# Graph attention over gathered edges: three buffers of slot masks and left factors, maxima of the next batch made within the current one, weights kept in PSUM

## The edit

`in_row_t` and `left` get three buffers. The masks and left factors of the next batch are made after the first and second group of the current one. The right factors of the next batch are copied by ScalarE after group 1, transposed by TensorE before the sums of group 2, and its maxima are taken by VectorE after the messages of group 3; TensorE spreads the left factors and turns the maxima before the sums of group 3. VectorE does the messages of a group ahead of adding the sums of the batch before. A copy of the weights of VectorE's two tiles in each group goes to free columns of `ps_sum` in PSUM, and the products read it there. The indices of the next batch are staged one step earlier. The number of matmuls, transposes and gathers stays.

```diff
--- before.py
+++ after.py
@@ -975,9 +975,9 @@
             rows = sb(s2, "rows", [P, RING, BT, RW])
             breaks = sb(s2, "lane_breaks", [LANES, RING, G + 1])
             ranks = sb(s2, "ranks", [P, SW], BF16)
-            in_row_t = sb(s2, "in_row_t", [P, SW], BF16)
+            in_row_t = sb(s2, "in_row_t", [P, RING, SW], BF16)
             in_row = keys[:].rearrange("p (t r) -> p t r", r=P)
-            left = sb(s2, "left", [P, GP, 3 * HEADS], BF16)
+            left = sb(s2, "left", [P, RING, GP, 3 * HEADS], BF16)
             in_group = sb(s2, "in_group", [P, G])
             hr_kept = sb(s2, "hr_kept", [P, GT, HEADS, GP])
             left_slot = sb(s2, "left_slot", [P, BT, HEADS])
@@ -999,11 +999,12 @@
             ps_turned = pb(s2, "ps_turned", [P, G], BF16)
             so_far = ps_hr[0:LANES, :]
             ps_sum = pb(s2, "ps_sum", [P, GP, 512])
+            weights = ps_sum[:, :, 320:320 + VT * HEADS].rearrange("p g (k h) -> p g k h", k=VT)
             ps_left = ps_left_bank[:, 0:BT * 3 * HEADS].rearrange("p (t q h) -> p t q h", t=BT, h=HEADS)
             ps_top = ps_top_bank[:].rearrange("p (k l) -> p k l", k=GT)[:, :, 0:LANES].rearrange("p k (h g) -> p k h g", h=HEADS)
             names = ([f"indices_staged{u}" for u in range(RING)] + [f"gathered{u}" for u in range(RING)] + [f"breaks_in{u}" for u in range(RING)] +
                      ["ranks_in", "in_row_t_made", "left_copied", "hr_copied", "hr_turned", "so_far_made", "in_group_made", "left_spread", "top_turned", "slot_chain2",
-                      "below_made", "extras_made", "exp_made", "acc_cleared", "in_row_turned", "in_row_kept", "messages_made", "last_messages_made", "summed", "row_chain", "delta_made",
+                      "below_made", "extras_made", "exp_made", "weights_kept", "acc_cleared", "in_row_turned", "in_row_kept", "messages_made", "last_messages_made", "summed", "row_chain", "delta_made",
                       "scale_made", "carried", "part_made", "acc_added", "ready"])
             S = {n: sem(n) for n in names}
             block = s2.enter_context(nc.Block())
@@ -1025,16 +1026,25 @@
             def exists(n):
                 return not isinstance(n, int) or 0 <= n < NP
 
+            def following(i, u):
+                return (i, u + 1) if u + 1 < RING else (i + 1, 0)
+
             def heads_of(u):
                 return rows[:, u, :, 0:TW].rearrange("p t (h c) -> p t h c", h=HEADS)
 
             @block.sync
             def _(sp):
+                def stage(i, u):
+                    wait(sp, f"gathered{u}", i * 16 * BT)
+                    sp.sem_inc(waits_passed, 1)
+                    sp.dma_start(indices[:, u, :], columns[:, bass.ds(i * RING + u, 1), :].rearrange("p a k -> p (a k)")).then_inc(S[f"indices_staged{u}"], 16)
+
+                stage(0, 0)
+
                 def step(i, u):
                     n = i * RING + u
-                    wait(sp, f"gathered{u}", i * 16 * BT)
-                    sp.sem_inc(waits_passed, 1)
-                    sp.dma_start(indices[:, u, :], columns[:, bass.ds(n, 1), :].rearrange("p a k -> p (a k)")).then_inc(S[f"indices_staged{u}"], 16)
+                    if exists(n + 1):
+                        stage(*following(i, u))
                     wait(sp, "in_group_made", n - RING + 1)
                     sp.sem_inc(waits_passed, 1)
                     sp.dma_start(breaks[:, u, 0:G], breaks_kept[bass.ds(n, 1), :, :].rearrange("a h (g t) -> (a h g) t", g=GP)).then_inc(S[f"breaks_in{u}"], 16)
@@ -1061,14 +1071,16 @@
                     wait(act, "acc_added", n * GP * HEADS)
                     act.activation(scale[:], delta[:], ACT.Exp).then_inc(S["scale_made"], 1)
 
+                def keep_hr(i, u):
+                    wait(act, f"gathered{u}", (i + 1) * 16 * BT)
+                    wait(act, "hr_turned", i * RING + u)
+                    act.activation(hr_kept[:].rearrange("p k h g -> p g k h"), heads_of(u)[:, :, :, HD].rearrange("p (g k) h -> p g k h", g=GP), ACT.Copy).then_inc(S["hr_copied"], 1)
+
+                keep_hr(0, 0)
+
                 def step(i, u):
                     n = i * RING + u
                     heads = heads_of(u)
-                    wait(act, f"gathered{u}", (i + 1) * 16 * BT)
-                    wait(act, "hr_turned", n)
-                    act.activation(hr_kept[:].rearrange("p k h g -> p g k h"), heads[:, :, :, HD].rearrange("p (g k) h -> p g k h", g=GP), ACT.Copy).then_inc(S["hr_copied"], 1)
-                    if exists(n - 1):
-                        scales(n - 1)
                     wait(act, "below_made", n + 1)
                     act.activation(heads[:, :, :, HD], below[:], ACT.Exp).then_inc(S["exp_made"], 1)
                     wait(act, "exp_made", n + 1)
@@ -1076,11 +1088,15 @@
                         wait(act, "in_row_turned", n * GP + g + 1)
                         wait(act, "summed", (n - 1) * GP + g + 1)
                         act.activation(in_row[:, g * GT:(g + 1) * GT, :].rearrange("p k r -> p (k r)"), ps_turned[:], ACT.Copy).then_inc(S["in_row_kept"], 1)
+                        if g == 0 and exists(n - 1):
+                            scales(n - 1)
                         for k in range(VT, GT):
                             t = g * GT + k
                             for h in range(HEADS):
                                 act.activation(heads[:, t, h, 0:HD], heads[:, t, h, 0:HD], ACT.Copy,
                                                scale=heads[:, t, h, HD:HP]).then_inc(S["last_messages_made"], 1)
+                        if g == 1 and exists(n + 1):
+                            keep_hr(*following(i, u))
                 turns(act, step)
                 scales(NP - 1)
 
@@ -1098,17 +1114,17 @@
                 def block_number(g):
                     return dve.value_load(block_of[0:1, bass.ds(g, 1)], min_val=0, max_val=NT - 1)
 
-                def row_masks(n):
+                def row_masks(n, u):
                     wait(dve, "ranks_in", n * 16 + 16)
-                    wait(dve, "left_spread", n)
-                    wait(dve, "in_row_turned", n * GP)
-                    dve.tensor_scalar(in_row_t[:], ranks[:], iota_p[:], None, ALU.is_equal).then_inc(S["in_row_t_made"], 1)
-
-                def copy_left(n, g):
+                    wait(dve, "left_spread", n - RING + 1)
+                    wait(dve, "in_row_turned", (n - RING + 1) * GP)
+                    dve.tensor_scalar(in_row_t[:, u, :], ranks[:], iota_p[:], None, ALU.is_equal).then_inc(S["in_row_t_made"], 1)
+
+                def copy_left(n, u, g):
                     b = block_number(n * GP + g)
                     if g == 0:
-                        wait(dve, "left_spread", n)
-                    dve.tensor_copy(left[:, g, :], left_parts[:, bass.ds(b, 1), :, :].rearrange("p a q h -> p (a q h)")).then_inc(S["left_copied"], 1)
+                        wait(dve, "left_spread", n - RING + 1)
+                    dve.tensor_copy(left[:, u, g, :], left_parts[:, bass.ds(b, 1), :, :].rearrange("p a q h -> p (a q h)")).then_inc(S["left_copied"], 1)
 
                 def group_maxima(i, n, u):
                     wait(dve, "hr_turned", n + 1)
@@ -1177,32 +1193,42 @@
                         a = acc[:, bass.ds(b, 1), h * HP:(h + 1) * HP].rearrange("p a c -> p (a c)")
                         dve.scalar_tensor_tensor(a, a, scale[:, 0, h, g:g + 1], part[:, g % 2, h, :], ALU.mult, ALU.add).then_inc(S["acc_added"], 1)
 
+                def keep_weights(n, u):
+                    wait(dve, "exp_made", n + 1)
+                    dve.tensor_copy(weights, heads_of(u)[:, :, :, HD].rearrange("p (g k) h -> p g k h", g=GP)[:, :, 0:VT, :]).then_inc(S["weights_kept"], 1)
+
                 def messages(n, u, g):
                     heads = heads_of(u)
                     if g == 0:
-                        wait(dve, "exp_made", n + 1)
+                        wait(dve, "weights_kept", n + 1)
                     t = g * GT
                     dve.tensor_tensor(heads[:, t:t + VT, :, 0:HD], heads[:, t:t + VT, :, 0:HD],
-                                      heads[:, t:t + VT, :, HD:HP].broadcast_to([P, VT, HEADS, HD]), ALU.mult).then_inc(S["messages_made"], 1)
+                                      weights[:, g].unsqueeze(3).broadcast_to([P, VT, HEADS, HD]), ALU.mult).then_inc(S["messages_made"], 1)
 
                 def step(i, u):
                     n = i * RING + u
-                    group_maxima(i, n, u)
+                    slot_steps(n, u)
                     if exists(n - 1):
                         row_steps(n - 1)
-                    slot_steps(n, u)
+                    keep_weights(n, u)
+                    j, w = following(i, u)
                     for g in range(GP):
+                        messages(n, u, g)
+                        if g == GP - 1 and exists(n + 1):
+                            group_maxima(j, n + 1, w)
                         if exists(n - 1):
                             add_sums(n - 1, g)
```

(55 more changed lines are left out.)

## The computation

```python
h = (x @ W).reshape(n, NHEAD, OUT_FEATS)          # 6250 nodes, 4 heads, 64 features
h_l = (a_l * h).sum(-1)
h_r = (a_r * h).sum(-1)
e = h_l[row] + h_r[col]
e = jnp.where(e > 0, e, ALPHA * e)
m = jax.ops.segment_max(e, row, num_segments=n)
m = jnp.where(jnp.isfinite(m), m, 0.0)
ex = jnp.exp(e - m[row])
denom = jax.ops.segment_sum(ex, row, num_segments=n)
att = ex / (denom[row] + 1e-16)
msg = att[:, :, None] * h[col]
out = jax.ops.segment_sum(msg, row, num_segments=n)
```

## The kernel as it stood

| | |
|---|---|
| time, median of 3 | 4349.92 us (4349.77 to 4352.87) |
| profiled execution | 4351.1 us, span 4349.3 us |
| busy over the span | PE 2554.7, DVE 3092.3, ACT 1980.1, POOL 2099.0 us |

### Its profile

One profiled execution on the slowest core, in us unless ns is written; L12 is line 12 of the kernel. 1 busy time (PEld: TensorE's weight loads), 2 busy tenths in 40 slices (PEclk: granted clock), 3 DMA queues, 4 the chain that ended last, 5 costly groups with the idle time before them and its releaser, 6 DMA issues. The chain is left out here.

```text
span 4349.3 us, 68500 instructions
## 1 busy us (share of the span) xinstructions
PE 2554.7 (59%) x15059; PEld 2018.6 (46%) x15059; DVE 3092.3 (71%) x8003; ACT 1980.1 (46%) x6009; POOL 2099.0 (48%) x2038
## 2 busy tenths in 40 slices
PE   0011157453666666666666666666666437999996
PEld 0011124232444444444444444444444337999996
DVE  7998987746666666666666666666666756888885
ACT  3000012252554555445554455554545445777774
POOL 0000000005777777777777777777777271222221
PEclk9975578676777777777777777777777558999998
DMA  2000000004444444444444444444444236777775
GB/s 74 0 0 0 0 29 28 15 0 135 130 131 131 129 129 127 134 128 129 127 127 132 128 129 128 128 132 129 127 129 128 76 139 191 211 209 217 210 210 163
DMA packets 257521, 502.29 MB, mean 115 GB/s; under 512 B 57260, under 2 KB 163574, under 8 KB 256704
## 3 DMA queue, kind: packets, MB, share of 16 engines
q0 software_dynamic: 107616, 268.44, 23.0%
q1 hardware_dynamic: 140896, 222.28, 16.0%
q10 hardware_dynamic: 8960, 11.04, 0.8%
HBM read 452.74 MB, written 54.33 MB: 117 GB/s over the span
## 5 line engine op out<-in xcount | busy, mean ns | idle before, releaser
L1054 POOL DMA_INDIRECT rows<-table,indices x1808 | 1808.4, 1000 | 1557.9 <-DMA indices<-columns 1008.4
L1250 PE MATMUL ps_sum<-rows,keys 128*128 128x265 f32 x3616 | 1122.5, 462 | 248.8 <-ACT rows L1082 243.7
L1250 PEld LDWEIGHTS ps_sum<-rows,keys 128*128 128x128 f32 x3616 | 781.4, 228 | 486.9 <-ACT rows L1082 213.2
L1082 ACT ACTIVATE rows<-rows 128x64 f32<-128x64 f32 x3616 | 908.1, 338 | 0.0
L1117 DVE TENSOR_TENSOR_SCAN ps_hr<-lane_breaks,ps_hr 16x512 f32<-16x512 f32 x113 | 137.5, 1217 | 473.2 <-PE ps_hr L1226 468.2
L1178 DVE SCALAR_TENSOR_TENSOR acc<-acc,scale,part 128x65 f32 x1808 | 399.5, 283 | 66.5 <-DVE part L1171 17.8
L1675 POOL DMA_INDIRECT sums<-acc,token_i x112 | 179.4, 1601 | 552.0 <-DVE acc L1750 525.3
L1238 PE MATMUL ps_turned<-identb,in_row_t 128*128 128x128 bf16 x1808 | 232.3, 269 | 290.1 <-DVE rows L1140 209.2
L1078 ACT ACTIVATE keys<-ps_turned 128x512 f32<-128x512 bf16 x452 | 265.4, 587 | 264.0 <-PE ps_turned L1238 263.3
L1171 DVE TENSOR_TENSOR part<-ps_sum,scale 128x260 f32<-128x260 f32 x452 | 193.8, 429 | 240.0 <-issue 238.7
L1238 PEld LDWEIGHTS ps_turned<-identb,in_row_t 128*128 128x128 bf16 x1808 | 154.7, 118 | 408.4 <-DVE rows L1140 169.5
(11 more groups left out here) (346 smaller groups left out, 3951.9 us busy)
## 6 DMA issues: line engine op xcount, KB each, us to landing
acc<-in_L_ffn_W_dram SPq DMA_DIRECT2D x112, 1024.0 KB, 5.5
ranks<-ranks_kept SPq DMA_DIRECT2D x113, 512.0 KB
rows<-table,indices POOLq DMA_INDIRECT x1808
acc<-in_slots SPq DMA_DIRECT2D x56, 258.0 KB
table<-acc ACTq DMA_DIRECT2D x49, 130.0 KB, 1.9
X<-in_x_dram SPq DMA_DIRECT2D x6, 1024.0 KB
breaks_kept<-breaks SPq DMA_DIRECT2D x4, 1024.0 KB, 7.1
lane_breaks<-breaks_kept SPq DMA_DIRECT2D x113, 32.0 KB
```

The lines of the kernel that those rows point to most:

```text
L1054: pool.indirect_dma_start(rows[:, u, t, 0:TW], None, table, bass.IndirectOffsetOnAxis(indices[:, u, t:t + 1], 0)).then_inc(S[f"gathered{u} ...
L1082: act.activation(heads[:, t, h, 0:HD], heads[:, t, h, 0:HD], ACT.Copy, scale=heads[:, t, h, HD:HP]).then_inc(S["last_messages_made"], 1)
L1250: ins = pe.matmul(ps_sum[:, g, 0:TW + HEADS + 1], in_row[:, g * GT + k, :], rows[:, u, g * GT + k, 0:TW + HEADS + 1], start=(k == 0), stop ...
```

## A guess before measuring

The prediction took GpSimd's gather issue to bound the edge stage: 16 x (0.95 + 0.30) + 0.3 = 20.3 us a batch, 0.55 us less, times 113 is 62 us off. It forecast 4288 us, between 4262 and 4328.

## On the chip

The kernel now needs 1.2% less time.

| | before | after |
|---|---|---|
| time, median | 4350.78 us (4 runs) | 4299.01 us (4 runs) |
| ratio | | 0.9882 (0.9870 to 0.9895) |
| span of the profiled execution | 4349.3 us | 4296.8 us |
| GpSimd busy | 2099.0 us | 2043.4 us |

A forecast was written before the change was run, and what follows sets the result against it.

The forecast's parts named there:

- GpSimd as the bound: Edge stage: GpSimd, issuing 1808 gathers, sets the pace at 20.87 us a batch, idling only 0.30 us before each gather.
- The product of two SBUF tiles holds up a gather: Edge stage: gathers issued during VectorE's 0.69 us message product are lengthened; weights read from PSUM remove that delay.
- Earlier maxima and three buffers are no lever of their own: Edge stage: they shorten a loop that, once shorter, waits for GpSimd; no separate gain was counted.
- all 62 us: Edge stage: the whole forecast gain, 0.55 us a batch times 113, from shorter gather issues.
- The 4.3 us for which VectorE waited at its scan: Edge stage: VectorE's 4.32 us wait for transposed right factors, blamed on gathers that had landed late.
- The size of the sum: Edge stage: 16 x (0.95 + 0.30) + 0.3 = 20.3 us a batch, 0.55 us less, 62 us in all.
- The delay of all gathers: Edge stage: mean issue 1.00 us against 0.95 undisturbed, about 0.8 us a batch, 90 us in all.
- The undisturbed issue with its gap: Edge stage, GpSimd: 0.95 us for an undisturbed gather issue plus 0.30 us idle ahead of it.
- What the mask comparison and the copies still cost: Edge stage: delay left to gathers after the change, 0.2 to 0.4 us a batch; the sum used 0.3.
- The way to a slower kernel, a compute loop of 21.3 us: Edge stage: longer VectorE chain and early gather waits close a loop above GpSimd's 20.87; 4400 us, chance of slower 0.06.

## Review

### Why the prediction was right in time and wrong in one step

The main cause of the outcome: a gather's issue on GpSimd sets the pace of the edge stage, and it became shorter, 969 ns on the mean instead of 1000, because VectorE's product no longer takes both inputs from SBUF; and the new order shortened the loop of the compute engines, so that the shorter issue could be used. The whole change took 51.8 us off (4299.01 against 4350.78 us). Both parts were needed: the operand in PSUM alone gave nothing (4347.8 us), and the new order alone was 15 us slower (4366.1 us).

- **GpSimd as the bound: right.** After its first wait its idle time was the 0.30 us ahead of each of 1808 gathers, before and after. 16 gathers of 0.969 + 0.304 us make 20.37 us, and the measured batch took 20.38 us (first scan to first scan of the next batch).
- **The product of two SBUF tiles holds up a gather: right, and shown.** In the changed kernel, with the weights read from SBUF again and nothing else altered, the mean issue rose to 1007 ns and the time to 4366.1 us (ratio to the kernel before 1.0040, 1.0026 to 1.0054), 67 us above the changed kernel. In the changed kernel 227 gathers had the point 0.11 us after their start inside a product and none of them was lengthened; in the kernel before there were 324, with 71 us of excess over 0.955 us. About 58 us of that is the product's alone: 93 of the 324 also met the mask comparison, which set the end of 90 of them.
  The Trainium skill, "SBUF — State Buffer", section "Who interferes with whom", says that a VectorE instruction with two SBUF inputs contends with a GpSimd instruction that reads SBUF. These measurements agree with it.
- **"Earlier maxima and three buffers are no lever of their own": true as a statement, and yet the step that failed.** The sum took all 62 us from the operand and put the order at nothing. The old order with the weights in PSUM had issues of 971 ns and still took 4347.8 us (ratio 0.9995, 0.9985 to 1.0004): it gained nothing. With only a quarter of the gathers the old loop took 20.48 us a batch and the new one 17.78 us. GpSimd before took 20.88 us. By these numbers the operand alone should have gained 0.4 us a batch, 45 us; it gained 0.07 us a batch, because with all gathers running the old loop took 20.81 us. There TensorE was granted 0.77 of its clock instead of 0.81, and VectorE's mask comparison and copies took 0.16 us a batch longer. That this loop and not GpSimd held the kernel is shown by ScalarE, which from 1200 to 2900 us never waited for gathered rows. The prediction had said that the loop would be shortened; it had not asked how much of the gain would remain if it were not. That its time came out all the same owes something to luck: the new loop was short enough, and nothing in the sum had priced it. The row that could have warned stood in the trace before: ScalarE's copy of the right factors waited for gathered rows in only 48 batches of some 82, 81.9 us in all. The 4.3 us for which VectorE waited at its scan were put down to late gathers. With a quarter of the gathers, and rows always at hand, the scan still waited 3.6 us a batch, so most of it was part of the loop.
- **The late indices as the true brake: refuted.** In the old order with weights in PSUM GpSimd did wait for indices. Staging them one step earlier left 36.6 us of waits for TensorE's sums in their place, and the kernel took 4363.0 us.
- **The size of the sum: close, by errors that partly cancel.** The delay of all gathers was put at 0.8 us a batch, 90 us, and is 82 us. The prediction had 20.3 us a batch, 0.55 us less; measured are 20.38 us, 0.50 us less, 56 us over 113 batches. The undisturbed issue with its gap is 1.259 us (0.955 + 0.304) and not the rounded 1.25, which adds 0.14 us a batch. What the mask comparison and the copies still cost was put at 0.2 to 0.4 us and is 0.23 us (26 us of excess over 113 batches); the sum used 0.3, which takes 0.07 us back. The stage starts 1.4 us later and its drain is 2.1 us longer, and that leaves the span 52.5 us shorter.
- **The way to a slower kernel, a compute loop of 21.3 us: did not come.** The new loop can run at 17.8 us. The added copy of the weights cost the old loop nothing that shows (20.48 us with it and without it, one run each with a quarter of the gathers).

What stays open: why TensorE's granted clock is 0.77 in the old order with all gathers and 0.81 with a quarter of them, or 0.82 in the new order with all of them; how much of the old loop's 0.33 us between a quarter of the gathers and all of them is this clock and how much VectorE's longer comparison and copies; and which part of the new order shortened the loop, since only the early indices were tried alone.

### To carry to other kernels

Where one engine is never idle and another loop feeds on it, measure the loop by itself (here by issuing a quarter of the gathers) before crediting a relief of the first engine. Take the result as the least that the loop needs: the old loop took 20.48 us so and 20.81 us with all gathers running. A relief of 0.5 us a batch was worth 0.07 us over that loop, and all of it once the loop was 3 us shorter than the bound. Where the consumer often does not wait for its supplier, its own loop may be nearly as long as the supplier's. Where GpSimd issues gathers back to back, look at what VectorE runs as each issue begins, and feed a long two-input product of VectorE from PSUM on one side.

### What the runs showed of the hardware

- **When a gather's issue meets a VectorE product of two SBUF tiles.** In the kernel before a gather was held where the product was still running 0.11 us after the gather's start, and then it took longer by the rest of the product: over the 323 such gathers the excess was the product's end less that point to within 0.01 us at the median (in 93 of them a mask comparison later in the issue added to it). In the changed kernel with the operand back in SBUF 181 of 207 such gathers were held; the other 26 met a product that began at most 0.04 us ahead of them or after them, and why these were spared is open. A product whose second input is in PSUM held none of 227.
- **A scan with one input in PSUM did not hold it, and short operations held it little or not.** 26 gathers of the kernel before had that point inside the addition of the logits (64 elements a partition, both inputs in SBUF), and 101 inside the scan of one SBUF and one PSUM input, 1.2 us long; their mean issue was 0.95 us in both cases. Of 402 gathers with that point inside an addition into `acc` (65 elements a partition, two inputs in SBUF, 0.28 us), 42 that no product followed at once were lengthened, by 0.01 to 0.08 us. The Trainium skill, "SBUF — State Buffer", section "🔬 SBUF: two separate sides", has the shared ports held for the full instruction; for the product of 512 elements that agrees, and for the short addition of the logits these 26 gathers show no hold.
- **The mask comparison acts at the other end.** It has one SBUF tile as input and writes 2048 bf16 elements a partition in 0.75 us. In the kernel before 98 comparisons began 0.12 to 0.43 us into an issue, and each of these issues ended 0.12 us after the comparison. The Trainium skill, "SBUF — State Buffer", section "A bandwidth-pool intuition that's wrong (but worth ruling out)", puts the wait of a DMA issued from GpSimd beside a VectorE `tensor_copy` at the end of the VectorE operation plus about 115 ns; the trace agrees. In the changed kernel 46 comparisons began 0.58 us or later into an issue, and these issues took at most 0.98 us: a comparison that comes late in an issue did not hold it.
